# Three rearrangements in a four-layer graph network: mask buffers of the edge pass, waits of the recurrent cell, attention sums and maxima

### What is the reference?

```python
h = relu(layernorm(x)); x = x + L0(h, adj)     # three heads over edges, two GRU cells
h = relu(layernorm(x)); x = x + L1(h, adj)     # hyperbolic layer: adj @ tangent
h = relu(layernorm(x)); x = x + L2(h, adj)     # graph attention
h = relu(layernorm(x)); x = x + L3(h, adj)     # spectral: adj.T @ h, scale, adj @ ..

# L0, attention values of an edge: sums over positive and negative neighbours
hp = (adj > 0) @ hW;  hm = (adj < 0) @ hW
# L0, GRU cell, twice (edge and node weights)
r = sigmoid(ir + hr); z = sigmoid(iz + hz); n = tanh(inn + r * hn)
out = (1 - z) * n + z * h
# L2
h = x @ W.T
a_src = (h * attn_src).sum(-1);  a_dst = (h * attn_dst).sum(-1)
s = leaky(a_src[None, :] + a_dst[:, None]) * (adj > 0);  s = s - max(s, axis=1)
```

### What does the change do?

Edge pass: four pairs of mask buffers instead of two; in chunk 0 the masks start before all statistics, `memset(sums)` stands later, TensorE multiplies groups 0 and 1 together at turn 5, and ScalarE's order of copies and relus is another. Recurrent cells: `gates` waits until the banks it writes have been read, no longer for `gru_out`; the wait for `gru_scaled` stands ahead of bank 3's product; `turn_gru` waits for `gate_n_in`; `scale_chunk(q-1)` stands in cell 1, ahead of `relu_chunk`. Attention: U2 = w2s times each attention vector, summed, is made once in chunk 1 of the cells on VectorE; `project_chunk` multiplies each block by U2 too (four products of two columns into bank 7), ScalarE copies the sums; normalising goes to ScalarE; the maxima start in chunk 4 (5, 5, 5 and 2 of them), and EARLY = 15.

```diff
-        mask_pos = [at(R + 32 + 4 * i, B, CH, dt=BF16) for i in range(2)]
-        mask_neg = [at(R + 40 + 4 * i, B, CH, dt=BF16) for i in range(2)]
+        mask_pos = [at(R + 32 + 4 * i, B, CH, dt=BF16) for i in range(4)]
+        mask_neg = [at(R + 48 + 4 * i, B, CH, dt=BF16) for i in range(4)]
...
-        EARLY = 10
+        EARLY = 15
...
-                if k >= 3:
-                    edge_group(0, k - 3)
+                if k == 5:
+                    edge_group(0, 0)
+                    edge_group(0, 1)
+                elif k > 5:
+                    edge_group(0, k - 4)
...
-                for g in range(G - 3 if q == 0 else 0, G):
+                for g in range(G // 2 if q == 0 else 0, G):
...
-                    pe.wait_ge(S["gru_out"], n - 1)
-                    if cell == 0 and q >= 2:
-
-                        pe.wait_ge(S["gru_scaled"], q - 1)
+                    pe.wait_ge(S["gate_z"], n - 1)
+                    pe.wait_ge(S["gate_n_in"], n - 1)
...
+                if cell == 0 and q >= 2:
+
+                    pe.wait_ge(S["gru_scaled"], q - 1)
                 pe.matmul(bank[3][:], wh[cell][:, 2 * C:], HT[:, chunk_q], start=True, stop=True).then_inc(S["gates_done"], 1)
...
-                pe.wait_ge(S["gru_out"], min(2 * q + 3, 2 * Q))
+                pe.wait_ge(S["gru_out"], 2 * q + 2)
+                if q + 1 < Q:
+                    pe.wait_ge(S["gate_n_in"], 2 * q + 3)
...
-                    last = pe.matmul(banks[6][:, b * P:(b + 1) * P], hT4[:, b * P:(b + 1) * P], w2s[:], start=True, stop=True)
+                    pe.matmul(banks[6][:, b * P:(b + 1) * P], hT4[:, b * P:(b + 1) * P], w2s[:], start=True, stop=True)
+                    last = pe.matmul(banks[7][:, 2 * b:2 * b + 2], hT4[:, b * P:(b + 1) * P], U2[:], start=True, stop=True)
...
+            root_quarter(0)
+            act.wait_ge(S["u_ready"], 1)
+            act.activation(U[:], banks[4][:, 0:6], ACT.Copy).then_inc(S["u_ready"], 1)
+            relu_group(0)
+            for k in range(1, Q):
+                relu_group(k)
+                if k == 1 or k == 2:
+                    root_quarter(k)
+                elif k == 4:
+                    root_quarter(3)
+                turn_copy(0, k - 1)
+                if k >= 2:
+                    copy_values(k - 2)
...
+                    if cell == 1 and q:
+                        scale_chunk(q - 1)
                     if cell == 1 and q >= 2:
                         relu_chunk(q - 2)
...
-                    if cell == 0 and q:
-                        scale_chunk(q - 1)
...
                 root(2, q)
+                act.wait_ge(S["ln_factors"], q + (Q + 1))
+                for b in range(B):
+                    last = act.activation(h4[:, b, :], X[:, q * B + b, :], ACT.Relu, bias=ln[:, 2, b:b + 1], scale=ln[:, 1, b:b + 1])
+                last.then_inc(S["h_ready"], 1)
...
                 act.wait_ge(S["mx_done"], q + (G + 1))
+                act.activation(s[:, 0:2, q * B:q * B + B], banks[7][:, 0:2 * B].rearrange("p (b k) -> p k b", k=2), ACT.Copy)\
+                    .then_inc(S["edge_ends_copied"], 1)
...
-                if g >= 2:
-                    dve.wait_ge(freed[g - 2], q + 2)
+                if g >= 4:
+                    dve.wait_ge(freed[g - 4], q + 2)
                 elif q:
-                    dve.wait_ge(freed[g + 6], q + 1)
+                    dve.wait_ge(freed[g + 4], q + 1)
...
             statistics_quarter(1)
+            factors_quarter(1)
+            statistics_quarter(2)
             dve.wait_ge(S["first_loaded"], 64)
+            edge_masks(0, 0)
+            factors_quarter(2)
+            statistics_quarter(3)
+            edge_masks(0, 1)
+            factors_quarter(3)
             v.memset(sums, 0.0).then_inc(S["sums_cleared"], 1)
...
+            edge_masks(0, 2)
+            split_quarter(0)
+            edge_masks(0, 3)
+            split_quarter(1)
+            edge_masks(0, 4)
+            edge_masks(0, 5)
             split_quarter(2)
-            edge_masks(0, Q - 2)
+            edge_masks(0, 6)
             split_quarter(3)
-            edge_masks(0, Q - 1)
+            edge_masks(0, 7)
...
+                    if q == 1 and cell == 0:
+
+                        for i in range(2):
+                            tt(TMP[:, i, :], w2s[:], avec[:, 1 + i, :], ALU.mult)
+                            ch(v.tensor_reduce(U2[:, i:i + 1], TMP[:, i, :], AX.X, ALU.add))
...
-                normalise(2, q, h4)
-                if q > B:
-                    row_maxima((EARLY - 1) // 2 + (1 if q == Q - 1 else 0))
-                dve.wait_ge(S["mx_copied"], q + (G + 1))
-                m4 = M2[:, bass.ds(q * B, B), :]
-                for i in range(2):
-
-                    tt(tmp4, m4, avec[:, 1 + i, :].unsqueeze(1).broadcast_to([P, B, C]), ALU.mult)
-                    ch(v.tensor_reduce(s[:, i, :][:, bass.ds(q * B, B)], tmp4, AX.X, ALU.add))
+                factors(2, q)
+                if q >= B:
+                    row_maxima(EARLY // 3 if q < Q - 1 else 2)
                 if q % B == B - 1:
+                    dve.wait_ge(S["edge_ends_copied"], q + 1)
                     source_columns(q // B)
```

More of the change, by code:

```diff
@@ L195, in build @@
         w2s = sb("w2s", [P, C])
+        U2 = sb("U2", [P, 2])
         avec = sb("avec", [P, 4, C])
@@ L236, in build @@
              even_mask_stored odd_mask_stored den_out den_turned exp_in exp_out ready_to_store out_stored ones_ready
-             hT_stored last_exponents_ready depths_ready no_edge_ready sums_cleared pool_settled dve_settled cells_loaded""".split()
+             hT_stored last_exponents_ready depths_ready no_edge_ready sums_cleared pool_settled dve_settled
+             cells_loaded edge_ends_copied""".split()
         S = {n: sem(n) for n in names}
@@ L587, in edge_group @@
                     first, end = t == 0, t == T - 1
-                    pe.matmul(plus[0:VC, :], V19[:, t, :], mask_pos[g % 2][:, b, :], start=first, stop=end)
-                    last = pe.matmul(minus[NEG0:NEG0 + VC, :], V19[:, t, :], mask_neg[g % 2][:, b, :],
+                    pe.matmul(plus[0:VC, :], V19[:, t, :], mask_pos[g % 4][:, b, :], start=first, stop=end)
+                    last = pe.matmul(minus[NEG0:NEG0 + VC, :], V19[:, t, :], mask_neg[g % 4][:, b, :],
                                      start=first, stop=end)
@@ L884, in relu_group @@
                 last.then_inc(S["h_ready"], 1)
[L886 to L893, removed]
-                relu_group(2 * k)
-                if k:
-                    copy_values(2 * k - 1)
-                turn_copy(0, 2 * k)
-                relu_group(2 * k + 1)
+            root_quarter(0)
[11 more added lines that the diff above has]
+                    copy_values(k - 2)
             turn_copy(0, Q - 1)
@@ L1307, in factors @@
                     ch(final)
-            def normalise(l, q, h_of):
-                r, nb = ln[:, 1, :], ln[:, 2, :]
-                factors(l, q, last=False)
-                for b in range(B):
-                    (ch if b == B - 1 else ch.also)(v.tensor_scalar(h_of[:, b, :], x_tile(q, b), r[:, b:b + 1], nb[:, b:b + 1],
-                                                                    ALU.mult, ALU.add))
-                v.tensor_scalar(h_of, h_of, 0.0, None, ALU.max).then_inc(S["h_ready"], 1)
-                dve.wait_ge(S["h_ready"], q + (G * l + 1))
             def statistics_quarter(k):
@@ L1357, in edge_masks @@
                     ch(v.tensor_tensor(d, d, not_i[:].unsqueeze(1).broadcast_to([P, B, P]), ALU.mult))
[L1359 to L1360 removed]
+                if g >= 4:
+                    dve.wait_ge(freed[g - 4], q + 2)
                 elif q:
[L1362 to L1364 removed]
+                    dve.wait_ge(freed[g + 4], q + 1)
+                v.tensor_scalar(mask_pos[g % 4], groups[g], 0.0, None, ALU.is_gt).then_inc(S["masks_ready"], 1)
+                v.tensor_scalar(mask_neg[g % 4], groups[g], 0.0, None, ALU.is_lt)\
                     .then_inc(S["masks_ready"], 1)
```

11 lines of the change are left out of this document (removed).

### What did one profiled run look like?

One profiled execution on the slowest core, in us unless ns is written; L12 is line 12 of the kernel. 1 busy time (PEld: TensorE's weight loads), 2 busy tenths in 40 slices (PEclk: granted clock), 3 DMA queues, 4 the chain that ended last, 5 costly groups with the idle time before them and its releaser, 6 DMA issues.

```text
span 2806.3 us, 18155 instructions
## 1 busy us (share of the span) xinstructions
PE 2201.6 (78%) x5910; PEld 951.1 (34%) x5910; DVE 1996.6 (71%) x2335; ACT 1488.0 (53%) x1468; POOL 173.7 (6%) x289
## 2 busy tenths in 40 slices
PE   5674556555589999999997399940199989999997
PEld 3221222222234444444443244420033324444443
DVE  5986999999798888888867655689999994000000
ACT  2005999999877777777756622220287874000000
POOL 1001111112110000000000000002100000000000
PEclk9766777877799999999999799975599999999999
DMA  8999888989754333333330088957566557988994
GB/s 271 387 387 362 308 345 349 352 345 395 295 188 154 117 123 122 125 123 113 105 120 0 1 314 283 302 210 266 183 228 232 200 189 243 304 299 299 304 313 145
DMA packets 189359, 659.48 MB, mean 235 GB/s; under 512 B 13968, under 2 KB 26736, under 8 KB 145872
## 3 DMA queue, kind: packets, MB, share of 16 engines
q1 hardware_dynamic: 161408, 551.89, 56.8%
q0 software_dynamic: 27856, 106.43, 9.9%
HBM read 611.92 MB, written 46.33 MB: 235 GB/s over the span
## 4 chain that ended last, share of the span: by engine, by line
PE 58%; DVE 24%; issue 7%; DMA 4%; ACT 3%; SPq 3%; POOL 0%; DVEq 0%; POOLq 0%; ACTq 0%
PE bank L658 24%; PE bank L837 16%; DVE arena L1540 12%; PE bank L791 7%; PE bank L743 6%; SPq L281 3%; DMA arena<-in_adj 2%; PE bank L796 2%; PE bank L635 1%; DVE arena L1521 1%; DVE arena L1363 1%; DVE arena L1864 1%; DVE arena L1275 1%; DMA arena<-in_adjT 1%; DVE arena L1810 1%
## 5 line engine op out<-in xcount | busy, mean ns | idle before, releaser
L658 PE MATMUL bank<-arena 128*128 128x512 f32 x1536 | 661.0, 593 | 15.5 <-DVE arena L1603 15.5
L1540 DVE CUSTOM_DVE_ANT_0 arena<-arena 128x2048 f32<-128x2048 bf16 x192 | 435.6, 2319 | 14.5 <-DVE arena L1540 7.8
L837 PE MATMUL bank<-arena 128*128 128x512 f32 x1024 | 442.0, 592 | 0.3 <-ACT arena L1161 0.3
L1603 DVE TENSOR_TENSOR arena<-arena 128x2048 f32<-128x2048 f32 x192 | 433.4, 2284 | 3.4 <-ACT arena L1024 2.0
L658 PEld LDWEIGHTS bank<-arena 128*128 128x128 f32 x1536 | 292.3, 190 | 383.9 <-issue 383.9
L982 ACT ACTIVATE arena<-arena 128x2048 f32<-128x2048 f32 x192 | 384.0, 2001 | 30.4 <-DVE arena L1540 15.7
L635 PE MATMUL bank<-arena 128*128 128x512 f32 x512 | 270.2, 685 | 126.0 <-ACT arena L963 112.6
L1015 ACT ACTIVATE arena<-arena 128x2048 f32<-128x2048 f32 x128 | 244.3, 1910 | 150.7 <-DVE arena L1592 150.6
L1879 DVE TENSOR_TENSOR arena<-arena,bank 128x512 f32<-128x512 f32 x8 | 5.3, 686 | 418.7 <-PE bank L811 418.7
L837 PEld LDWEIGHTS bank<-arena 128*128 128x128 f32 x1024 | 193.4, 190 | 238.3 <-issue 237.7
L791 PE MATMUL bank<-arena 128*128 128x512 f32 x512 | 238.0, 608 | 24.0 <-DVE arena L1864 23.9
(11 more groups left out here) (252 smaller groups left out, 2128.9 us busy)
## 6 DMA issues: line engine op xcount, KB each, us to landing
arena<-in_adjT SPq DMA_DIRECT2D x384, 1024.0 KB, 5.2
arena<-in_adj SPq DMA_DIRECT2D x128, 1024.0 KB, 5.3
mask_d<-arena POOLq DMA_DIRECT2D x64, 512.0 KB, 7.3
arena<-mask_d POOLq DMA_DIRECT2D x64, 512.0 KB, 4.7
arena<-hw_d SPq DMA_DIRECT2D x64, 192.0 KB, 2.4
arena<-e_d POOLq DMA_DIRECT2D x6, 1024.0 KB, 11.5
hw_d<-hw_c POOLq DMA_DIRECT2D x32, 192.0 KB, 6.0
arena<-nm_d POOLq DMA_DIRECT2D x6, 1024.0 KB, 9.5
```

The lines of the kernel that those rows point to most:

```text
L658: last = pe.matmul(banks[B * half + b][:], hw_ring[n % HRING][:, h * C:(h + 1) * C], probs[k % 4][:, b * CH:(b + 1) * CH], start=(t == 0 a ...
L837: last = pe.matmul(banks[spec_banks[half][b]][:], stationary[:, t, :], ring[slot][:, b * CH:(b + 1) * CH], start=(t == 0), stop=(t == T - 1))
L1540: v.tensor_tensor_reduce(logits[k % 3], mask, e_row, FAR_UNIT, FAR, ALU.add, ALU.min, NMF[:, col:col + 1])\
L1603: v.tensor_tensor(probs[k % 4], probs[k % 4], ring[k // HEADS % HRING], ALU.mult)\
```

### How fast was the old version?

| | us |
|---|---|
| median of 3 runs | 2810.07 (2807.92 to 2817.86) |
| the profiled execution | 2808.01 |
| its span in the trace | 2806.3 |
| TensorE busy | 2201.6 (78%) |
| VectorE busy | 1996.6 (71%) |
| ScalarE busy | 1488.0 (53%) |
| TensorE clock over the span | 0.895 of full |

### What did the forecast say?

Bounds by stage: matrix loads (edge pass), VectorE's loop (cells), TensorE (hyperbolic layer), VectorE alone (behind chunk 7). Terms -11.3 - 8.6 + 6.3 - 21.0 = -34.6 us from 2808.0 give 2773.4, stated as 2774; range 2760 to 2791.

### Did it help?

Run time went down by 1.5%.

The kernel after the change takes 2771.77 us (median; 2770.49 to 2772.22), the one before beside it 2811.65 (2807.92 to 2817.86). The ratio is 0.985, with a 95% interval of 0.983 to 0.987: faster by 1.5%. The forecast was 2774, the range 2760 to 2791.

What follows compares the result with a forecast made beforehand.

Steps and rivals of the forecast that it cites:

- edge pass: Loads of the matrix: DMA engines idle 3 us instead of 14.6, so -11.3 us; bounds 7 to 12.5 gained.
- cells: Recurrent cells: VectorE's 1.70 us gate wait goes, a collision with GpSimd's add stays; -8.6 us, bounds 3 to 15.
- hyperbolic layer: TensorE's added two-column products cost 0.9 us a chunk in seven chunks: +6.3 us, bounds 4 to 12.
- behind chunk 7: VectorE ahead of the attention: fewer maxima, no normalising or sums, an earlier start, less a new wait: -21.0 us.
- the collision at the line named: Cells: line 1275 on 128x4 takes above 1 us where it meets GpSimd's add, line 479.
- Rival (a): Cells: no collision, so 15 us gained instead of 8.6, 2767 us, chunk of 13.1; chance 0.15.
- the step named: Cells: products start some 4 us earlier, so cell 1's gate is ready and the 1.70 us wait goes.
- rival (d): Hyperbolic layer: two-column products let TensorE's clock fall, 27 us more per low chunk; 2828 with two; chance 0.03.
- the new wait: Behind chunk 7: VectorE waits for `edge_ends_copied` before the source columns, 2.7 us (1 to 4).
- (b): One of the three gains is not paid, most likely cells or edge pass: some 2784 us; chance 0.22.
- (c): Change does not do what it says: lost edge gain, bad bounds elsewhere, only -10.7 us, 2797; chance 0.05.

Runs made afterwards that it cites:

- waits_as_before: Kernel after the change, but gates again waits for gru_out of the cell before the last: 2766.84 us beside 2812.26, ratio 0.983.
- cells_only: Kernel before with the cells' part of the change alone: 2797.19 us beside 2814.07, ratio 0.9945.
- scale_as_before: Kernel after the change, but scale_chunk stands again in cell 0, behind the tanh of the third gate: 2773.25 us beside 2812.26, ratio 0.986.
- sums_together: Kernel after the change with w2s and U2 in one tile, one product of 130 columns per block: 2765.60 us beside 2813.03, ratio 0.983.
- three_more: Kernel after the change with w2s and U2 in one product, memset(sums) ahead of the first masks, a third maximum in chunk 7: 2760.03 us beside 2812.26.
- pairs_only: Kernel before with four pairs of mask buffers, its old order of chunk 0 kept: 2806.36 us beside 2814.07, ratio 0.9975.
- all_four: three_more together with the old wait of gates for gru_out: 2755.72 us beside 2811.30, ratio 0.980.
- small_add: Kernel after the change, but GpSimd's add in the cells touches one column of one tile instead of 128x512: 2768.13 us beside 2813.03.

### Why was the prediction right, point by point?

| term | forecast | spans |
|---|---|---|
| edge pass | -11.3 | -11.5 where the cells begin |
| cells | -8.6 | -10.0 |
| hyperbolic layer | +6.3 | +6.3 |
| behind chunk 7 | -21.0 | -21.2 |
| given back in the attention | 0 | +0.7 |
| sum | -34.6 | -35.7 |

**Edge pass.** The mechanism held: VectorE's masks, factors and first split in chunk 0 come within 0.8 us of the times worked out, and (1.05 - 0.77) / 1.05 x 12 = 3.2 us of idle DMA are left ahead of 42 us. Part of the agreement is luck. The forecast had 2.3 us there and 0.7 from 44.7 to 45.4, where nothing is idle. It priced every group at the step of the low level (0.42), but from 41.86 on it is 0.22, and groups 2 to 7 end 1 to 5 us earlier than worked out. And 14.6 less 3 is 11.6, not the 11.3 written. From 30 to 63 us the idle time falls by 11.3 us (DMA shares 0.58 and 0.94), the first maximum comes 12.5 earlier; the 1.2 between them I did not follow. 1.0 is given back before the cells begin, which the sum did not have.

**Cells.** The chunk came out at 14.00 for 14.1, with the collision at the line named, at 1.18 for "above 1". Rival (a), no collision, was wrong for this kernel, but its 13.1 is what waits_as_before reaches. The 10.0 us are 0.4 in chunk 0, which the forecast did not count, 1.9 in chunk 1 for 2.3, 0.9 in chunk 2 and 1.17 in each of the other five for 1.05. U2 costs 1.3 in chunk 1 (13.22 us, 11.93 in cells_only) for 1.1. The last 1.0 is the stall at 1552.53, which the forecast did not count: a fallen clock in the old loop. What was wrong is the step "The products of a chunk go ahead once the banks are read, some 4 us earlier, so cell 1's gate is ready". The products do go ahead, but the gate is ready without that too, as waits_as_before shows, and the head start has its price in where the add lands. That 8.6 is near the measured 10.0 is luck in part: the step named is not what removes the wait, and of the 1.4 between them the stall makes up 1.0. What waits_as_before and scale_as_before both keep is `turn_gru`'s new wait, by which the transposes no longer stand behind cell 0's output. It is the likely cause, and no run shows it by itself.

The Trainium skill ("SBUF — State Buffer", section "Who interferes with whom") says that a VectorE instruction with at most one SBUF input, outside the two-port modes, does not contend with GpSimd, and that one with two SBUF inputs does, against a GpSimd instruction that reads SBUF. By that rule, and the traces agree, lines 1632 and 1633 keep 0.75 and 0.69 beside the add, while lines 1289 and 1644, with two SBUF inputs, do not (1.18 for 0.17, 1.64 for 0.69). Line 1272 has one SBUF input and was held all the same, 0.95 for 0.42; whether it ran in a two-port mode no row shows.

**Hyperbolic layer.** 0.89 us a chunk for 0.9, seven times. The row that priced it, passes of seven columns at 0.11, was the right neighbour: sums_together takes exactly this out again. The clock stayed at 0.99 and rival (d) fell. VectorE kept up, also in chunk 4, where it waited 3.52 us for the source row.

**Behind chunk 7.** 21.2 for 21.0; the new wait was 2.42 for 2.7, and sums_together and three_more take it away in two steps, 1.4 and 1.0.

**Sum.** The forecast median of 2774 was 2.2 too high although the sum of the terms was within 1.1. Between the medians the gain is 39.9 us for the 36 forecast. The profiled execution of before (2808.01) was one of its better ones; others take up to 2817.86. The old loop pays for drops of the clock and the new one, where a drop was seen, did not, which would also fit that the executions of after lie within 1.7 us and those of before within 10; traces of those others there are none. All three gains were paid, so rivals (b) and (c) fell.

### What carries over to other kernels?

When two engines can stand in each other's way, an earlier start is not a gain by itself: look at what the moved instruction will run beside, and let it run beside instructions that read PSUM. Price a narrow fp32 product (up to 130 columns here) by its passes, not by its columns, and put narrow operands beside a wide one that uses the same weights. The old loop of the cells paid 1 to 2 us for a drop of TensorE's clock, and one profiled execution may show hardly any of it: compare several, and compare stages.

### What did the runs show of the hardware?

- fp32 passes of 2, 7, 128 and 130 columns all take 0.11 us at the full clock: 0.89 for eight of 130 or of 128, and 0.89 more a chunk for eight of two columns.
- GpSimd's tensor_tensor of 128x512 holds VectorE's instructions with two SBUF inputs until it ends, however small they are (128x4: 0.17 to 1.18), and leaves those with one input in PSUM alone (0.75 and 0.69 as without it). A tensor_scalar of 128x512 with its one input in SBUF is held too (0.42 to 0.95).
- The granted clock fell in the old loop of the cells, where TensorE had been busy for 45.6 of 60 us (1465 to 1525 in before) with no gap above 1.5 us (the gaps of 1.32 and 1.45 ahead of line 678): 0.66 from 1540 to 1545 us in before, 0.83 from 1520 to 1540 in pairs_only. In the new loop, with 47.3 of those 60 us busy in after and gaps of 1.75 ahead of line 694, it stayed at 1.00; so it did in waits_as_before and all_four, which keep the old wait of `gates`. small_add, busiest with 53.8, fell to 0.70 once. What decides was not tried.
- In the first 40 us of after and 63 us of before the granted clock is printed as 1.00 while the products take the durations of the low level (steps of 0.42, not 0.22).
